# Six pieces of ScalarE and VectorE work, the variance and one value fill placed in other slots of an attention kernel's turn

**Trace summary.** The page is one execution under the profiler, slowest core; times in us unless marked ns, Lnnn a source line. Parts: engine busy times, 40 slices in busy tenths (PEclk is TensorE's granted clock), DMA queues, the critical chain, the costliest instruction groups (busy, mean ns, idle before and its releaser), DMA issues.

```text
span 4231.6 us, 62442 instructions
## 1 busy us (share of the span) xinstructions
PE 4131.3 (98%) x23200; PEld 2379.5 (56%) x23200; DVE 3307.9 (78%) x3333; ACT 2709.2 (64%) x4868; POOL 3839.7 (91%) x1865
## 2 busy tenths in 40 slices
PE   8999999999999999999999999999999999999997
PEld 5555555555555555555555555555555555555552
DVE  6777887777887788877778877878777788778774
ACT  4666666666666666666666666666666666666664
POOL 3999999999999999999999999999999999999996
PEclk8999999999999999999999999999999999999997
DMA  5323334323343233343332432333432324323321
GB/s 168 81 71 71 80 86 101 84 73 87 77 101 96 71 71 82 85 100 91 81 76 74 100 96 72 70 84 83 116 89 70 77 70 101 96 75 70 82 71 45
DMA packets 173198, 356.57 MB, mean 84 GB/s; under 512 B 32992, under 2 KB 72032, under 8 KB 172896
## 3 DMA queue, kind: packets, MB, share of 16 engines
q1 hardware_dynamic: 172896, 352.58, 34.1%
HBM read 77.21 MB, written 38.27 MB: 27 GB/s over the span
## 4 chain that ended last, share of the span: by engine, by line
PE 81%; DVE 9%; POOL 3%; ACT 3%; issue 2%; DMA 0%; SPq 0%; POOLq 0%; ACTq 0%; DVEq 0%
PE ps_s L674 22%; PE ps_o L702 20%; PE ps_m L689 18%; PE ps_x L767 7%; PE ps_x L748 5%; DVE row_neg L643 5%; POOL sums L446 3%; PE ps_x L778 3%; ACT probs L523 2%; DVE y L624 2%; PE ps_x L726 1%; PE ps_x L732 1%; PE ps_x L756 1%; DVE parts L560 1%; DVE inv_sum L591 1%
## 5 line engine op out<-in xcount | busy, mean ns | idle before, releaser
L446 POOL TENSOR_TENSOR sums<-sums,probs 128x1024 f32<-128x1024 f32 x1280 | 3037.4, 2412 | 107.6 <-ACT probs L523 105.3
L523 ACT ACTIVATE probs<-ps_s 128x512 f32<-128x512 f32 x4096 | 2285.8, 598 | 1237.4 <-PE ps_s L674 1227.8
L643 DVE TENSOR_REDUCE row_neg<-ps_m 128x1 f32<-128x1024 f32 x2048 | 2439.1, 1213 | 727.5 <-PE ps_m L689 723.3
L674 PE MATMUL ps_s<-q_stack,k_stack 98*128 98x512 f32 x4096 | 1581.8, 443 | 50.4 <-ACT probs L523 42.1
L674 PEld LDWEIGHTS ps_s<-q_stack,k_stack 98*128 98x128 f32 x4096 | 732.7, 188 | 778.8 <-issue 355.7
L689 PE MATMUL ps_m<-k_stack,q_stack 96*128 96x512 f32 x4096 | 1136.2, 398 | 6.1 <-DVE row_neg L643 3.2
L702 PE MATMUL ps_o<-probs,v 128*32 128x512 f32 x8192 | 993.0, 603 | 0.0
L446 POOL TENSOR_TENSOR sums<-probs 128x512 f32<-128x512 f32 x512 | 738.1, 1472 | 244.8 <-ACT probs L523 244.7
L689 PEld LDWEIGHTS ps_m<-k_stack,q_stack 96*128 96x128 f32 x4096 | 773.4, 190 | 193.3 <-DVE row_neg L643 28.1
L702 PEld LDWEIGHTS ps_o<-probs,v 128*32 128x32 f32 x8192 | 214.6, 109 | 447.6 <-issue 406.1
L748 PE MATMUL ps_x<-attn,wo 128*128 128x512 f32 x500 | 253.5, 598 | 0.8 <-DVE attn L595 0.8
(11 more groups left out here) (102 smaller groups left out, 2074.1 us busy)
## 6 DMA issues: line engine op xcount, KB each, us to landing
q_stack<-parts SPq DMA_DIRECT2D x256, 256.0 KB, 4.1
k_stack<-parts SPq DMA_DIRECT2D x256, 256.0 KB, 4.4
scratch<-in_x SPq DMA_DIRECT2D x32, 1024.0 KB, 5.7
q_stack<-parts SPq DMA_DIRECT2D x256, 128.0 KB, 4.4
k_stack<-parts SPq DMA_DIRECT2D x256, 128.0 KB, 4.0
y<-in_x SPq DMA_DIRECT2D x32, 1024.0 KB, 5.0
scratch<-stat_q SPq DMA_DIRECT2D x256, 128.0 KB, 2.7
out_y<-y SPq DMA_DIRECT2D x32, 1024.0 KB, 6.9
```

What stands on the lines that cost most here:

```text
L446: pool.tensor_tensor(acc, first, probs[:, u % PRING, cols], ALU.add).then_inc(summed, 1)
L523: act.activation(probs[:, u % PRING, j * HALF:(j + 1) * HALF], ps_s[:, j % 2, :], ACT.Exp, scale=SCALE).then_inc(exp_done, 1)
L643: dve.tensor_reduce(row_neg[:, step % 2, c:c + 1], ps_m[:, c % 2, :], mybir.AxisListType.X, ALU.max, negate=True).then_inc(chunk_maxed, 1)
L674: pe.matmul(ps_s[:, j % 2, :], k_stack[0:ROWS, s // 2, j, t * P:(t + 1) * P], q_stack[0:ROWS, s // 2, s % 2, j, :], start=True, stop=True) ...
```

**Starting point.**

- median of 3 runs: 4232.37 us (4232.24 to 4234.16)
- the profiled execution, its own time: 4233.46 us
- its span: 4231.6 us
- mean granted TensorE clock: 0.99
- TensorE matmul busy: 4131.3 us (98%)
- GpSimd busy: 3839.7 us (91%)
- VectorE busy: 3307.9 us (78%)
- ScalarE busy: 2709.2 us (64%)
- the chain that ended last, by engine: TensorE 81%, VectorE 9%, GpSimd 3%, ScalarE 3%, issue 2%
- ScalarE idle for centring (L624) / for rescaling (L627): 70.6 us / 68.6 us

**Task.**

```python
B, C, H, W = (8, 256, 64, 64); S = 2; A = 4; NH = 8        # 32 (area, image) pairs, L = 1024 tokens each
qkv = jnp.einsum('balc,adc->bald', xa, W_in) + b_in[None, :, None, :]
q, k, v = jnp.split(qkv, 3, axis=-1)                       # 8 heads of 32
scores = jnp.einsum('balhd,bamhd->bahlm', q * scale, k)
attn = jax.nn.softmax(scores, axis=-1)
o = jnp.einsum('bahlm,bamhd->balhd', attn, v).reshape(b, A, L, c)
o = jnp.einsum('balc,adc->bald', o, W_out) + b_out[None, :, None, :]
y = o + xa
mu = jnp.mean(y, axis=-1, keepdims=True)
var = jnp.mean((y - mu) ** 2, axis=-1, keepdims=True)
y = (y - mu) * jax.lax.rsqrt(var + EPS) * gamma + beta
```

**Change tried.** The low parts of x, the centring and the rescaling are placed at other places of VectorE. The high part of x is made at the end of the turn before instead of in slot 1. The second square goes from slot 9 to slot 11, so the variance goes from slot 11 to 13. The fills of values in slots 18, 20 and 22 take two, two and one tile instead of one, two and two.

```diff
-    (9, END, "rowsum", 0, CUR), (10, END, "qk", 1, NEXT), (11, END, "var", 0, LAST), (12, END, "v", (1, 2), NEXT),
-    (13, MID, "maxrow", 2, CUR), (14, END, "qk", 2, NEXT), (16, END, "qk", 3, NEXT),
-    (17, END, "rowsum", 1, CUR), (18, END, "v", (3, 1), NEXT), (20, END, "v", (4, 2), NEXT),
-    (21, MID, "maxrow", 3, CUR), (22, END, "v", (6, 2), NEXT), (24, END, "qk", 4, NEXT),
+    (9, END, "rowsum", 0, CUR), (10, END, "qk", 1, NEXT), (12, END, "v", (1, 2), NEXT),
+    (13, MID, "maxrow", 2, CUR), (13, END, "var", 0, LAST), (14, END, "qk", 2, NEXT), (16, END, "qk", 3, NEXT),
+    (17, END, "rowsum", 1, CUR), (18, END, "v", (3, 2), NEXT), (20, END, "v", (5, 2), NEXT),
+    (21, MID, "maxrow", 3, CUR), (22, END, "v", (7, 1), NEXT), (24, END, "qk", 4, NEXT),
...
-X_HIGH, X_LOW = {(1, 4): (0, 1)}, {(1, 2): (0,), (3, 2): (1,)}
+X_HIGH, X_LOW = (SLOTS - 1, 4), {(0, 2): (0,), (1, 0): (1,)}
...
-CENTRE, SQUARES = {(8, 2): (0,), (9, 2): (1,)}, {(9, 4): (0, 1)}
+CENTRE, SQUARES = {(8, 2): (0,), (9, 0): (1,)}, {(9, 4): (0,), (11, 4): (1,)}
 SPREAD = (17, 2)
-RESCALE, AFFINE = {(24, 2): (0,), (25, 2): (1,)}, {(25, 4): (0, 1)}
+RESCALE, AFFINE = {(24, 2): (0,), (25, 0): (1,)}, {(25, 4): (0, 1)}
...
-                if NEXT in turn.has:
-                    for t in (X_FIRST if turn.edge(-1) else X_HIGH).get((u, place), ()):
-                        act.wait_ge(x_loaded, p.plus(1).at(N_X, N_X))
+                pairs = [p.plus(1)] * (turn.edge(-1) and (u, place) in X_FIRST)
+                pairs += [p.plus(2)] * ((u, place) == X_HIGH and p.off + 2 < PAIRS)
+                for nxt in pairs:
+                    for t in range(CT):
+                        act.wait_ge(x_loaded, nxt.at(N_X, N_X))
                         act.activation(x_hi[:, t, :], x_raw[:, t, :], ACT.Copy).then_inc(x_hi_made, 1)
```

**After the run.** Change in run time: +1.2%.

The changed kernel takes 4283.58 us (4279.66 to 4286.4, four runs) against 4233.26 us of the kernel before in the same comparison: a ratio of 1.0116, 95% interval 1.0099 to 1.0134, 50 us slower. The forecast was 4241 us.

A forecast was written before the change was run, and what follows sets the result against it. TensorE was taken to bound the kernel; gains of 2.4 us and losses of 2.8 us a turn were summed to 0.3 us lost, about 9 us over 31 turns, giving 4241 us, between 4203 and 4262.

The forecast's parts named there:

- TensorE bounds the kernel: Whole turn: only about 3 us of some 131 are not TensorE's own work; changes count tenths of a microsecond at single slots.
- The two waits taken away: Slots 9 and 25: ScalarE no longer waits for VectorE's second half, nor TensorE for the exponential; gains about 0.8 and 0.9 us.
- The two new stalls: Slots 9 and 25: second centring or rescaling delays L560 and the row sums; losses about 1.2 and 1.0 to 1.2 us.
- The strongest way to the other side: Centring and rescaling run at 1.22 us with GpSimd idle, new stalls near 0.5 us each; 1 us a turn won, about 4202 us.
- The second value tile in slot 18: Slot 18, where the chain runs through VectorE's reductions: a second value tile there recovers a loss read as 0.75 us.
- The parts of x: Low parts in slots 0 and 1 delay slot 2's maxima, some 0.3 us; high part ahead of slot 0's exponentials, about 0.2.
- The sum: Per turn: gains of 2.4 us against losses of 2.8 us, given as 0.3 us lost, about 9 us over 31 turns.

**Why the direction was right and the size wrong.**

**The main cause.** VectorE does the second centring (slot 9) and the second rescaling (slot 25) ahead of the first maximum, and so ahead of the low part of the q/k projection, whose read frees the single bank `ps_x` for the row sums. The row sums start 5.44 us into the slot instead of 3.73, as soon as that read ends: slots 9 and 25 grew from 5.56 and 5.57 us to 7.30 and 7.29. These two moves alone, made in the kernel before, gave 4285.89 us against 4230.91; put back in the changed kernel, they left 4209.52 us. Of each 1.7 us about 1.1 us are there because the moved operation runs beside GpSimd and waits for it: with GpSimd held back until it was done, the slots grew by 0.64 and 0.63 us only, and the kernel took 4215.91 us, less than before the change.

**The forecast that TensorE bounds the kernel and that slots can be summed.** It held. The entries of the slot table add up to the turn's 1.65 us within 0.1, and the inner turns give the 50 us. A turn of the kernel before takes 129.18 us and not some 131: the stretch that was read, 1996.8 to 2127.7 us, runs into the next turn, which starts at 2125.85.

**The two waits taken away, priced at 0.8 and 0.9 us.** They measured 0.76 and 0.91 us. The square need not have moved for it: with VectorE's order alone changed, slot 10 fell to 3.34 us too; and with the square moved and the order put back, it was 3.37 us.

**The two new stalls, priced at 1.2 us and 1.0 to 1.2 us.** This is the step that failed, and it explains 1.2 us of the 1.3 us a turn that the forecast missed. The mechanism, a read of the bank that comes late because the moved operation stands ahead of it, was right; the term was mis-sized: the stalls measured 1.74 and 1.72 us.

The larger part of the error, 0.9 us over both slots, is the length of the moved operation. The forecast took 1.88 us, which the second centring had in its old place, as an upper bound for its new one; the rescaling had the same length there:

```profile
2101.48 1.88 DVE L627 TENSOR_TENSOR y<-y,scratch 128x1024 f32<-128x1024 f32 x1
```

That length is the operation's 1.22 us plus nearly all that is left of the GpSimd piece beside it (in the old place 0.80 us were left, and 1.22 and 0.80 are 2.02 against 1.88 measured), so it depends on when the operation starts. In its new place it starts 0.11 us behind GpSimd's first piece, with almost the whole piece still to come, and takes 2.32 us. With GpSimd held back the same operations took 1.22 us. The smaller part, 0.3 us, is the forecast's own arithmetic: the read of the bank ended at 2037.04 us and the row sums began at 2037.61, so 1.88 us more give a stall of 1.31 and not about 1.2; in slot 25, 2100.43 against 2101.03 gives 1.28 and not 1.0 to 1.2. The same sums with 2.32 us give 1.75 and 1.72.

In the trace of the changed kernel the two take turns: the centring ended 1.08 us after GpSimd's piece did, and GpSimd's next piece, 1.26 to 1.35 us long where it is not held up, took 2.25 us. The Trainium skill says so in "SBUF — State Buffer": by its section "Who interferes with whom" a VectorE instruction with two SBUF inputs contends with a GpSimd instruction that reads SBUF, and by "SBUF: two separate sides" the one that starts first gets the shared port pair for the whole instruction. The trace agrees on who waits and until when; it does not show the ports.

**The strongest way to the other side, near 4202 us if centring and rescaling ran at 1.22 us.** Its condition did not hold in the changed kernel. Made to hold by an added wait of GpSimd, it gave stalls of 0.64 and 0.63 us for the forecast 0.5 and a kernel of 4215.91 us, faster than before by 15 us instead of about 30.

**The second value tile in slot 18, priced at a gain of 0.75 us.** Half of it came. Slot 19 lost its stall (4.55 to 3.86 us, by 0.69), but slot 22 gave up the tile, and slot 23 grew from 3.86 to 4.18 us. Slots 22 and 23 now have the lengths that slots 6 and 7, also with one value tile, have in both kernels, 2.69 and 4.18 us. The forecast priced the slot that received work and not the one that gave it; the net is 0.37 us. The trace of the changed kernel points at the exponentials for slot 23, and no run tests it. With the short slot 22 the score matmuls come closer together, ScalarE runs four exponentials without a gap, and the second score matmul of slot 23 waits for one of them: the first two take 1.00 us, against 0.67 us in the kernel before (last row). VectorE is idle for 0.58 us there before its first maximum.

```profile
2112.96 2.38 ACT L526 ACTIVATE probs<-ps_s 128x512 f32<-128x512 f32 x4 [0.31 <-PE ps_s L677]
...
2113.72 1.00 PE L677 MATMUL ps_s<-q_stack,k_stack 98*128 98x512 f32 x2
...
2114.21 0.19 PEld L677 LDWEIGHTS ps_s<-q_stack,k_stack 98*128 98x128 f32 x1 [0.41 <-ACT probs L526]
...
2115.22 2.36 DVE L646 TENSOR_REDUCE row_neg<-ps_m 128x1 f32<-128x1024 f32 x2 [0.58 <-PE ps_m L692]
```

```profile
2090.05 0.67 PE L674 MATMUL ps_s<-q_stack,k_stack 98*128 98x512 f32 x2
```

**The parts of x, priced at 0.3 us for the low and 0.2 us for the high part.** Slot 0 grew by 0.28 us in every kernel that has these moves and by nothing in the one without them. The trace puts it down to the high part, behind which the first exponential starts 0.97 us into the slot instead of 0.53; the high part was not moved on its own. The low parts cost nothing: slots 1 to 5 are unchanged within 0.01 us. The first of them now runs in 1.21 us, as GpSimd is idle there, and no longer in 2.16.

**The sum.** Forecast 0.3 us a turn, measured 1.65. The stalls account for 1.2 us more, the value tiles for 0.4 us more, and the parts of x for 0.2 us less. The upper end of the range, 4262 us, left room for 0.7 us a turn beyond the forecast, and the stalls alone took 1.2. That the direction came out says little for the forecast: it rested on 0.3 us between terms of 2.4 and 2.8.

**What was left in the change.** With the centring and rescaling one place later, between the two maxima and just behind the low part of the projection, the kernel took 4180.14 us, 51 us below the kernel before. What TensorE had lost in slots 10 and 26 behind ScalarE's waits stayed away (3.36 us each) and the stalls were gone (slots 9 and 25 at 5.56 us).

**What to carry to other kernels.**

When an operation moves on an in-order engine, list everything that now stands behind it and ask which of these frees a buffer that another engine needs soonest: here one place later, behind the read of the single PSUM bank, turned 50 us lost into 51 us won. A duration from a trace belongs to its moment; where two engines take turns, price a moved operation by its undisturbed length plus up to a whole instruction of the other, here 1.22 us plus 1.1 us of a piece of 1.35. Work given to a short slot is taken from another one, and both have to be priced.

**What the runs showed of the hardware that was not expected.**

- A two-input VectorE operation on 128x1024 float32 in SBUF took 1.22 us with GpSimd idle, 1.78 and 1.88 us when it started in the middle of a GpSimd piece, and 2.32 us when it started 0.11 us behind the start of one. The maxima, which read PSUM alone, took 1.16 to 1.23 us in every slot of the changed kernel, beside such pieces too.
- The cost is on both sides: GpSimd's four pieces took 6.02 to 6.07 us with the second centring in any of its three places beside them and 5.00 us without it. Letting GpSimd start later, once the second centring or rescaling was done, made the kernel 68 us faster than the changed one.
